# Moving row transfers ahead of stack loads on one DMA queue, and two DVE steps one chunk later, in a two-layer megakernel

**Profiler page.** The page is one execution under the profiler, slowest core; times in us unless marked ns, Lnnn a source line. Parts: engine busy times, 40 slices in busy tenths (PEclk is TensorE's granted clock), DMA queues, the critical chain, the costliest instruction groups (busy, mean ns, idle before and its releaser), DMA issues.

```text
span 5253.7 us, 65424 instructions
## 1 busy us (share of the span) xinstructions
PE 3725.9 (71%) x22528; PEld 2432.4 (46%) x22528; DVE 3412.0 (65%) x5952; ACT 1774.0 (34%) x3155; POOL 600.5 (11%) x452
## 2 busy tenths in 40 slices
PE   3576768676686776768777686766867767687766
PEld 2444536344363543536445363543635535364443
DVE  2266676765757667576666767657576675766657
ACT  1232324333243332333323243332433323333233
POOL 0001102011020100202011020110201002020111
PEclk7787888788797887878878787887878778788778
DMA  3132231212313032230322312123130322303210
GB/s 86 28 75 48 51 74 23 72 32 55 70 31 85 11 69 56 38 86 7 76 44 51 74 25 71 30 61 64 30 88 8 69 56 39 86 8 73 44 39 31
DMA packets 119583, 270.99 MB, mean 52 GB/s; under 512 B 18442, under 2 KB 80034, under 8 KB 114466
## 3 DMA queue, kind: packets, MB, share of 16 engines
q1 hardware_dynamic: 119204, 266.14, 24.2%
HBM read 222.03 MB, written 44.04 MB: 51 GB/s over the span
## 4 chain that ended last, share of the span: by engine, by line
PE 46%; DVE 22%; DMA 15%; issue 9%; ACT 5%; SPq 3%; POOL 0%; DVEq 0%; ACTq 0%; POOLq 0%
DMA part_scratch<-sb_parts 6%; PE ps_am L610 5%; PE ps_bb L777 5%; PE ps_bc L731 5%; DVE sb_hst L1151 5%; DMA sb_brow<-bc_scratch 4%; DMA sb_ks<-part_scratch 4%; DVE sb_mx L991 3%; PE ps_sc L560 2%; PE ps_bc L753 2%; PE ps_sc L585 2%; PE ps_am L612 2%; PE ps_bc L755 2%; PE ps_bc L754 2%; PE ps_sc L558 2%
## 5 line engine op out<-in xcount | busy, mean ns | idle before, releaser
L731 PE MATMUL ps_bc<-sb_hst,sb_ident 128*128 128x512 f32 x1024 | 699.1, 823 | 514.4 <-DVE sb_hst L1160 514.4
L991 DVE TENSOR_REDUCE sb_mx<-ps_sc 128x4 f32<-128x1024 f32 (+1 forms) x384 | 456.9, 1219 | 341.7 <-PE ps_sc L560 341.3
L1151 DVE TENSOR_TENSOR_SCAN sb_hst<-sb_da,sb_dbu 128x1024 f32<-128x1024 f32 x256 | 599.3, 2341 | 82.6 <-PE ps_bc L731 81.1
L731 PEld LDWEIGHTS ps_bc<-sb_hst,sb_ident 128*128 128x128 f32 x1024 | 231.7, 251 | 888.7 <-DVE sb_hst L1160 696.3
L1422 ACT ACTIVATE sb_tmp<-ps_sc 128x768 f32<-128x768 f32 x512 | 410.9, 809 | 450.2 <-PE ps_sc L591 448.1
L1501 ACT ACTIVATE sb_da<-sb_dt,sb_decay 128x510 f32<-128x510 f32 x512 | 339.3, 711 | 635.2 <-DVE sb_hst L1151 628.2
L558 PE MATMUL ps_sc<-sb_mask_qk,sb_identb 128*128 128x128 bf16 x2048 | 393.6, 255 | 165.3 <-DMA sb_ks<-part_scratch 87.8
L1635 POOL TENSOR_TENSOR sb_nb_acc<-sb_nb_acc,sb_brow 128x512 f32<-128x512 f32 x256 | 335.7, 1311 | 1203.4 <-ACT sb_brow L1535 1203.4
L1177 DVE TENSOR_TENSOR sb_dbu<-sb_brow,sb_u 128x1024 f32<-128x1024 f32 x256 | 313.6, 1230 | 240.3 <-DMA sb_brow<-bc_scratch 238.4
L610 PE MATMUL ps_am<-sb_tmp,sb_vaug 128*32 128x256 f32 x2048 | 347.9, 417 | 115.2 <-ACT sb_tmp L1422 106.3
L560 PE MATMUL ps_sc<-sb_ks,sb_qs 72*128 72x256 bf16 (+1 forms) x2048 | 408.7, 289 | 0.0
(11 more groups left out here) (209 smaller groups left out, 6975.5 us busy)
## 6 DMA issues: line engine op xcount, KB each, us to landing
sb_brow<-bc_scratch SPq DMA_DIRECT2D x128, 512.0 KB, 4.0
part_scratch<-sb_parts SPq DMA_DIRECT2D x288, 128.0 KB, 2.4
sb_qs<-part_scratch SPq DMA_DIRECT2D x128, 256.0 KB
sb_ks<-part_scratch SPq DMA_DIRECT2D x128, 256.0 KB
sb_x_yn<-bc_scratch SPq DMA_DIRECT2D x64, 512.0 KB, 3.9
sb_nb_acc<-bc_scratch SPq DMA_DIRECT2D x64, 512.0 KB, 4.2
sb_xin<-in_x SPq DMA_DIRECT2D x16, 256.0 KB, 2.9
sb_qs<-part_scratch SPq DMA_DIRECT2D x32, 128.0 KB
```

The costliest lines, as they stand in the source:

```text
L731: last = mm(bc.buf("y")[:, d * T:(d + 1) * T], ident[:, :], hsr.buf(use)[:, j * T:(j + 1) * T], start=False, stop=(g == NCH - 1 and j == 1))
L991: V.tensor_reduce(mx[:, 2 * s + qt, h0:h0 + 2 * T // n], sc.buf(use).rearrange("p (h k) -> p h k", k=n), AX.X, ALU.max, negate=True).then_ ...
L1151: V.tensor_tensor_scan(hsr.buf(use), dar.buf(use), dbr.buf(use), 0.0, ALU.mult, ALU.add)\
```

**Starting point.**

| what | value |
|---|---|
| time, median of 3 runs | 5261.94 us (5249.61 to 5269.33) |
| profiled execution, its own time | 5255.48 us |
| span from first to last instruction | 5253.7 us |
| PE busy | 3725.9 us, 71% |
| DVE busy | 3412.0 us, 65% |
| ACT busy | 1774.0 us, 34% |
| DMA, mean of the span | 52 GB/s |
| chain that ended last | PE 46%, DVE 22%, DMA 15%, issue 9%, ACT 5%, SPq 3% |

**Reference program.**

```python
x = x + attn(layernorm(x)); x = x + ffn(layernorm(x))
x = x + mamba_layer(layernorm(x)); x = x + moe(layernorm(x))
```

**Patch.** On SP, `stack` is cut in two functions, `write_parts` and `load_stack`, and `rows` in two, `b_rows` and `c_rows`; what each issues and waits for stays. In the part for attention 1 the rows of group 6 and 7 are issued earlier. On the other engines, `attend` 8 to 15 of attention 0 go one chunk later, with everything that hangs on `OUT_AT` and `NEXT_AT`; the turn of the second sequence's maxima goes on PE from ahead of chunk 0 to chunk 1 (behind `attend` 6 and 7), its splits on ACT and DVE to chunk 2; and `normalise` of the first half on DVE from chunk 0 to chunk 1. The order of the score buffers (`attention_uses(0)`) follows.

```diff
-SCORES_AT = [[6, 7], [8, 9], [10, 11], [12, 13], [14, 15]] + [[]] * (2 * NCH - 5)
-OUT_AT, NEXT_AT = 5, 8
+SCORES_AT = [[6, 7], [], [8, 9], [10, 11], [12, 13], [14, 15]] + [[]] * (2 * NCH - 6)
+OUT_AT, NEXT_AT = 6, 9
...
-        first = smax[0] + smax[1][:2] + mt[:1] + smax[1][2:4] + probs[0][:6] + [vt[0][0]] + smax[1][4:] + mt[1:]
+        first = (smax[0] + smax[1][:2] + mt[:1] + smax[1][2:4] + probs[0][:6] + [vt[0][0]] + smax[1][4:]
+                 + probs[0][6:] + mt[1:])
...
-                for g in (3, 4, 5):
-                    back(rows, g)
-                front(stack, 1, 0)
-                back(rows, 6)
-                front(stack, 1, 1)
-                back(rows, 7)
+                    back(b_rows, g)
+                    back(c_rows, g)
+                back(b_rows, 6)
+                front(write_parts, 1, 0)
+                back(c_rows, 6)
+                front(load_stack, 1, 0)
+                front(write_parts, 1, 1)
+                back(b_rows, 7)
+                back(c_rows, 7)
+                front(load_stack, 1, 1)
...
-                front(max_turn, 0, 1)
 
                 for c, (g, d) in enumerate(chunks):
+                    if c == 1:
+                        front(max_turn, 0, 1)
                     for n in SCORES_AT[c]:
                         front(attend, 0, n // (H // 2), n % (H // 2))
...
                     back(times_c, c)
+                    for s, half in normalised(([], [5], SCORES_AT[1])[c] if c < 3 else SCORES_AT[c - 1]):
+                        front(normalise, 0, s, half)
                     if c == 1:
                         for g in (4, 5):
                             front(maximum, 0, 1, g)
+                    if c == 2:
                         front(second_part, 0, 1)
-                    for s, half in normalised(SCORES_AT[c - 1] if c else [5]):
-                        front(normalise, 0, s, half)
...
-                front(first_part, 0, 1)
 
                 for c, (g, d) in enumerate(chunks):
+                    if c == 2:
+                        front(first_part, 0, 1)
```

More of the change, by code:

```diff
@@ L178, in attention_uses @@
     if a == 0:
[L179 to L182 removed]
+        first = (smax[0] + smax[1][:2] + mt[:1] + smax[1][2:4] + probs[0][:6] + [vt[0][0]] + smax[1][4:]
+                 + probs[0][6:] + mt[1:])
+    else:
+        first = smax[0] + smax[1][:2] + mt[:1] + smax[1][2:] + mt[1:] + probs[0][:6] + [vt[0][0]] + probs[0][6:]
+    return (up + first + probs[1][:2] + [vt[0][1]] + probs[1][2:6]
             + [vt[1][0]] + probs[1][6:] + [vt[1][1]])
@@ L405, in counted, with write_parts @@
                 return marks
-            def stack(it, a, wave):
-                of_parts, units = WAVES[wave]
+            def write_parts(it, a, wave):
+                of_parts, _ = WAVES[wave]
                 split = counted(*((p1_ready, p2_ready, p3_ready)[i].at(it, 2 * a + w + 1)
                                   for i in of_parts for w in range(2)))
-                copied, = counted(parts_out[wave].at(it, 16 * PART_DMAS[wave] * (a + 1)))
                 for n, i in enumerate(of_parts):
@@ L418, in stack, with load_stack @@
                               .then_inc(parts_out[wave].sem, 16)
+            def load_stack(it, a, wave):
+                copied, = counted(parts_out[wave].at(it, 16 * PART_DMAS[wave] * (a + 1)))
                 sp.wait_ge(*copied)
-                for n in units:
+                for n in WAVES[wave][1]:
                     rows = slice(2 * n * HD, min(2 * (n + 1) * HD, KS))
@@ L451, in dbc_rows, with b_rows, c_rows @@
                 sp.wait_ge(*copied)
-            def rows(it, g):
-                b = g % 2
+            def b_rows(it, g):
                 if g >= 2:
[L457 to L461, removed]
-                             bc_dram[2 * g:2 * g + 2, :].unsqueeze(0).to_broadcast([P, 2, T]))\
[L463 to L466, removed]
+                    read, = counted(dbr.filled(it, (g - 2, ND - 1)))
+                    sp.wait_ge(*read)
+                sp.dma_start(brow[:, g % 2, :, :],
+                             bc_dram[2 * g:2 * g + 2, :].unsqueeze(0).to_broadcast([P, 2, T]))\
+                  .then_inc(b_in[g % 2].sem, 16)
+            def c_rows(it, g):
+                read, = counted((base_ready.at(it, 1), out_stored.at(it, 0))[g] if g < 2
+                                else hsr.filled(it, (g - 2, ND - 1)))
+                sp.wait_ge(*read)
+                sp.dma_start(crow[g % 2], bc_dram[NS + 2 * g:NS + 2 * g + 2, :].unsqueeze(0).to_broadcast([P, 2, T]))\
+                  .then_inc(c_in[g % 2].sem, 16)
             def store(it):
@@ L475, in together @@
                 front, back = steps_of(a, b)
-                front(stack, 0, 0)
-                front(stack, 0, 1)
+                for wave in range(len(WAVES)):
+                    front(write_parts, 0, wave)
+                    front(load_stack, 0, wave)
                 back(dbc_rows)
-                back(rows, 0)
+                back(b_rows, 0)
+                back(c_rows, 0)
                 front(maxima, 0, 0)
-                back(rows, 1)
-                back(rows, 2)
+                back(b_rows, 1)
+                back(c_rows, 1)
+                back(b_rows, 2)
+                back(c_rows, 2)
                 front(maxima, 0, 1)
```

**Effect.** Run time went down by 4.3%.

The changed kernel takes 5034.52 us in the median (5028.95 to 5036.43, 4 runs), the kernel before on the same chip 5265.64. The ratio is 0.9565, with a 95% interval of 0.9542 to 0.9587. The profiled execution took 5033.77 us.

A forecast was written before the change was run, and what follows sets the result against it. In the chunks DVE, PE and ACT stand behind the scan, with 15.9 us per pass lost waiting for B rows. 15.9 + 1.8 - 2.8 = 14.9 per pass, 224 in 15, gives 5032, plus 6.5: 5038; range 4962 to 5128.

The forecast's parts named there:

- Group 6, gain 5.4: DVE's wait at chunk 12 goes, its B rows being issued ahead of the six part writes: 5.4 us per pass.
- Group 7, a wait of 2.8 stays: At chunk 14 DVE's wait for B rows falls from 10.5 us per pass to 2.8.
- Steps one chunk later, gain 1.8: On PE, DVE and ACT, scan 7 starts 2.8 us later than scan 6 did, one more chunk done: gain 1.8.
- One more plain chunk, 4.6: By scan 7 one chunk more is done than by the old scan 6, worth 4.6 us.
- The passes with a front or a back alone: Passes with no scan beside the stack: no gain, plus or minus 1 us.
- PE's clock in the tail left at 0.50: Last sums on PE stay at clock 0.50; at 1.00, 1.9 us less per pass, time 5010, 5 in 100.
- the 6.5: The median of the runs lies 6.5 us above the profiled execution, added to the 5032 forecast for that execution.
- The first: Rival: the 6.7 us gained at scan 2 stay to the end, 19.8 per pass, time 4965; 12 in 100.
- The second: Rival: the rows of group 7 keep their wait of 10.5, gain 7.2 per pass, time 5154; 14 in 100.
- The third: Rival: the stack's last loads come late for attention 1 on PE, up to 5418 us; 4 in 100.
- The fourth: Rival: SP stands at a moved wait as long as behind the loads, no gain, 5262 us; 3 in 100.
- The overtaking on the queue: A later DMA completes before an earlier one, ending chunk 14's wait: 2.8 us more per pass, time 4996; 5 in 100.

The follow-up runs named there:

- SP's order alone: The kernel before with only the sync engine's new functions and order, PE, DVE and ACT as before: 5072.39 us, ratio 0.9645.
- the split ahead of scan 2: The changed kernel with DVE's split of the second maximum moved from behind the product of chunk 2 to ahead of scan 2: 4987.93 us, again 4988.01.
- group 6 alone: The changed kernel with the rows of group 7 put back behind the six loads that end the stack: 5292.34 us, ratio 1.0062.
- all rows ahead: The changed kernel with B and C rows of group 7 ahead of all ten stack loads, behind the writes alone: 5061.62 us, ratio 0.9613.

**Why the prediction came out.**

Predicted were 5038, the median is 5034.5. By the steps:

1. *Group 6, gain 5.4.* Right: SP issues the B rows at 1917.31 and isn't held, and chunk 12 waits for nothing. But the gain isn't group 6's own; alone it gives nothing.
2. *Group 7, a wait of 2.8 stays.* Measured 38.0 / 15 = 2.5. The places on the clock were all about 3.3 too early, because the working set chunk c + 1 where chunk c stood, while scan 7 really stands 2.8 behind the old scan 6: the B rows went out at 1937.04 + 71.0 = 2008.0 (predicted 2004.7), and DVE wanted them at 2016.0 (2012.7). As issue and use shifted together, the difference held. The landing rested on the same bytes taking the same time, and that held: 15.8 from the issue of the C rows of group 6 to the landing, where the working had 2015.5 - 1999.2 = 16.3.
3. *Steps one chunk later, gain 1.8.* In the mean scan 7 stands at 49.1 after scan 0, and scan 6 stood at 46.3: 2.8 later, as predicted, with 4.6 of work more done (in the pass read it is 3.6 later). The parts of it: from split to first score 4.47 (4.5 expected), `attend` 8 and 9 4.27 (4.2). The turn of the values came late, so that the reductions started at 1942.5 on the old clock (1940.7 expected); the gap before the `attend` behind them took that up, and scan 2 came at 1949.8 (1949.0).
4. *One more plain chunk, 4.6.* It was 5.3: without the waits for rows, scan 6 to 15 took 65.8 - 15.9 = 49.9 before, and scan 7 to 15 takes 47.1 - 2.5 = 44.6 now. A plain chunk is 4.6, as predicted; the rest lies ahead of scan 11 (27.2 from scan 7 to 11, and 27.8 from scan 6 to 10 before), and the runs don't show its cause. With the 0.3 less of wait this makes the 15.8 per pass in the chunks, where the sum had 14.9.
5. *"The passes with a front or a back alone ... I give them nothing, plus or minus 1 us."* This step failed. The first pass is 344.73 - 337.48 = 7.2 longer. It has no scans that go on beside the later turn of the second maximum, and PE's wait for it grows from 0.53 to 6.45. The kernel with SP's order alone has no such loss (336.58), so the steps make it. Its size is not fixed: in the other nine profiles with these steps the wait is 5.7 to 6.3, and the first pass 3.2 to 8.1 longer than before.
6. *PE's clock in the tail left at 0.50.* Missed, and small. The last sum of the pass read ran at 1.98, and the way from scan 15 to attention 1 fell from 9.39 to 8.87, 0.5 and not the 1.9 that the prediction priced. The price took 3.78 for the last sum, from sums further ahead. In the kernel before, the two last sums took 6.00 together, so the last one about 2.3, and there was little left to gain:

```profile
2042.59 6.00 PE L731 MATMUL ps_bc<-sb_hst,sb_ident 128*128 128x512 f32 x8 [0.82 <-DVE sb_hst L1160]
```

What the sum did not have at all: attention 1 then takes 1.0 longer (198.19 against 197.15 to the next scan 0).

From scan 0 of the first back to that of the last, 15 passes save 15.3 each, 228.9; less 7.2 in the first pass that is 221.7, the difference of the spans. The sum had 224. So two misses of opposite sign, 0.4 per pass in favour (5 us) and 7.2 once against, made the sum look better than its terms: that is luck. So is part of the 5038: the profiled execution, forecast at 5032, took 5033.8, but the 6.5 by which the median was to lie above it was 0.8.

The rivals. The first (the early gain stays whole) didn't come; the split ahead of scan 2 shows what stood against it, the way of the second maximum, and gets 2.9 of it back. The second was wrong in its price: *"Then 5.4 + 1.8 = 7.2 per pass, 108, so 5154"* takes the wait at chunk 14 as a length that stays, and the kernel with group 6 alone shows that it is a landing time that stays: 5292, slower than before. So it was a second way to the slow side that the prediction didn't see. The third is real, as the kernel with all rows ahead shows, but in the changed kernel the loads go out early enough. The fourth didn't come: the C rows of group 6 go out at 1931.57, right behind the writes. The overtaking on the queue, which the prediction weighed with the Trainium skill's "DMA: Bandwidth & Descriptors" (Queues, rings and completion order), didn't take the wait away: the B rows of group 7 took 10.3 us behind four loads and three writes, and every transfer of the changed kernel whose landing is traced landed in the order of issue. Where the three writes are issued right behind row transfers, it does show: in the kernel with the rows of group 7 ahead of all loads, a write landed up to 1.0 us before the C rows of group 6 issued ahead of it, in each of the 15 passes.

**What to carry to other kernels.**

A wait for a DMA that lands by its queue's clock is not a length but a date: whoever removes an earlier wait only arrives sooner and waits longer, until the last late transfer of the stretch is moved too. Price such waits together, by the landing times, and price a moved step also in the passes that have nothing to hide it. When a wait moves to another engine, look whether its source can go into idle time that is already there: here one small step ahead of a scan that waits anyway was worth another 1%.

**What the runs showed of the hardware.**

The start of attention 1 is the same work in every pass, but its time goes with PE's granted clock. In the kernel with SP's order alone, two passes next to each other, from 10 to 16 us after the start of attention 1 (length, busy us (count) of PE, PEld, DVE, ACT and POOL, then PEclk, DMA share, GB/s):

```profile
760.50:766.50 6.00, 5.14 (x45) 3.83 (x42) 5.93 (x10) 0.33 (x2) 0.00 (x0) 1.00 0.01 1
1064.80:1070.80 6.00, 6.00 (x38) 5.44 (x37) 4.96 (x8) 0.26 (x1) 0.00 (x0) 0.50 0.01 1
```

The first ran at 1.00 (2.4 GHz) and took 197.1 to the next scan 0, the second at 0.50 (1.2 GHz) and took 199.9. At DVE's ninth reduction, 20.8 and 23.7 us after the start, the second is 2.9 behind, and at the end still 2.8. In the kernel before, all 14 passes read had 1.00 there; in the one with SP's order alone 6 of 14 had 0.50, in the one with group 6 alone 12 of 14. This accounts for most of the 1 to 2.5 us per pass behind the chunks, and for most of what the kernel with group 6 alone loses although its chunks are nearly as long as before. It is not all that moves this stretch: one pass of the kernel before took 200.2 with 1.00 there.

In the changed kernel the clock falls earlier: in the first 5 us of attention 1 it is below 1.00 in 12 of 14 passes (0.86 to 0.93 in ten of them), and it was 1.00 in all 14 before. The first 5 us in the pass read, in the changed kernel and in the kernel before:

```profile
1965.40:1970.40 5.00, 2.42 (x26) 1.81 (x25) 3.95 (x13) 0.00 (x0) 0.64 (x1) 0.88 0.00 0
...
2051.90:2056.90 5.00, 2.36 (x26) 1.76 (x23) 4.02 (x13) 0.00 (x0) 0.71 (x1) 1.00 0.00 0
```

In both PE stands for the maxima of DVE and is busy for about 2.4 of 5.00, and in both the clock falls: here within these 5 us, in the kernel before in the next 5 (0.66). The Trainium skill's "TensorE: Matmul & The Clock Gate" (Part 1: The HAM clock gate) has the clock depend on how busy PE was of late; these passes agree in so far as the fall follows a stretch in which PE waits. What makes it fall sooner in one pass than in another, with the same work ahead, the runs don't settle.
